# Cross-attention scores with keys on partitions: block-diagonal queries spread by DMA in place of four matmuls on block-diagonal keys

## What was changed

The keys-on-partitions scores take the transposed keys (KT, a plain copy that ScalarE adds after the four blocks) as weights and block-diagonal queries (QD) as the moving side, in one matmul of 512 columns. QD has two slots, filled from QT by four DMAs a row on SyncE's queue; KD has two slots in place of four. To make room, ON and OT have two slots, and the int weights of the FFN are loaded into the memory of HT.

```diff
+        KT = sb("KT", [128, GROUP, TILES, S], F32R)
+        QD, KD = (sb(n, [128, 2, TILES, 4, S], F32R) for n in ("QD", "KD"))
...
-        ON = sb("ON", [128, GROUP, C])
-        OT = sb("OT", [128, GROUP, S])
+        ON = sb("ON", [128, 2, C])
+        OT = sb("OT", [128, 2, S])
...
+        w_int = HT[:, :, 0:FF].bitcast(I32)
...  SyncE
+            def spread_q(L, n):
+                sp.wait_ge(L.q_sb, n + 1)
+                if n >= 2:
+                    sp.wait_ge(L.st_ps, TILES * (n - 1))
+                elif L is L1:
+                    sp.wait_ge(L0.st_ps, TILES * B)
+                for j in range(4):
+                    r = slice(32 * j, 32 * j + 32)
+                    sp.dma_start(QD[r, n % 2, :, j, :].bitcast(F32), QT[r, n % GROUP].bitcast(F32)).then_inc(L.qd_in[n % 2], 16)
+
+            sp.wait_ge(zeros, 2)
+            for L in (L0, L1):
+                next_ctx(L, 1)
+                for n in range(B):
+                    if n % GROUP == GROUP - 1:
+                        next_ctx(L, n // GROUP + 2)
+                    spread_q(L, n)
...  GpSimd, at the start
-            nc.gpsimd.memset(KD[:, 2:4].rearrange("p s t j k -> p (s t j k)").bitcast(F32), 0.0).then_inc(zeros, 1)
+            nc.gpsimd.memset(QD[:].rearrange("p s t j k -> p (s t j k)").bitcast(F32), 0.0).then_inc(zeros, 1)
...  TensorE
-                        nc.tensor.matmul(bank[S_BANK[n % 2]][:], QT[:, s, t, :], KD[:, s, t].rearrange("p j k -> p (j k)"),
+                        nc.tensor.matmul(bank[S_BANK[n % 2]][:], QT[:, s, t, :], KD[:, s % 2, t].rearrange("p j k -> p (j k)"),
...
                         if t == 0:
                             pe.wait_ge(L.mt_sb, GROUP * g + s + 1)
+                            pe.wait_ge(L.qd_in[s % 2], 64 * (GROUP // 2 * g + s // 2 + 1))
...
-                        for j in range(4):
-                            i = nc.tensor.matmul(dst[:, j * S:(j + 1) * S], KD[:, s, t, j, :], QT[:, s, t, :],
-                                                 start=False, stop=True, skip_group_check=True)
-                        i.then_inc(L.st_ps, 1)
+                        nc.tensor.matmul(dst[:], KT[:, s, t, :], QD[:, s % 2, t].rearrange("p j q -> p (j q)"),
+                                         start=False, stop=True, skip_group_check=True).then_inc(L.st_ps, 1)
...  ScalarE
                         act.wait_ge(L.k_ps, GROUP * g + s + 1)
+                        wait(act, L.s_ps, UNITS * g + TILES * (s - 1))
                         wait(act, L.st_ps, UNITS * (g - 1) + TILES * (s + 1))
                         nc.scalar.copy(*k_block(s, 0))
                         nc.scalar.copy(*k_block(s, 1))
...
                         nc.scalar.copy(*k_block(s, 2))
-                        nc.scalar.copy(*k_block(s, 3)).then_inc(L.k_sb, 1)
+                        nc.scalar.copy(*k_block(s, 3))
+                        nc.scalar.copy(KT[:, s].rearrange("p t k -> p (t k)"), bank[SIDE[1]][:]).then_inc(L.k_sb, 1)
```

More of the change, by code:

```diff
@@ L91, in build @@
         hmean = sb("hmean", [128, 2 * H])
-        w_int = sb("w_int", [128, 3, FF], I32)
         wgu = sb("wgu", [128, 2, FF])
@@ L116, in build @@
         QT = sb("QT", [128, GROUP, TILES, S], F32R)
-        KD = sb("KD", [128, GROUP, TILES, 4, S], F32R)
+        KT = sb("KT", [128, GROUP, TILES, S], F32R)
+        QD, KD = (sb(n, [128, 2, TILES, 4, S], F32R) for n in ("QD", "KD"))
         V = sb("V", [128, GROUP, H, 32])
@@ L217, in __init__ @@
                 self.k_sb = sem(f"{layer}_k_sb")
+                self.qd_in = [sem(f"{layer}_qd{n}_in") for n in range(2)]
                 self.s_ps = sem(f"{layer}_s_ps")
@@ L331, in _, with next_ctx @@
                 sp.dma_start(dst[:], a[n]).then_inc(wm_in, 16)
[L332 to L339, removed]
+            def next_ctx(L, g):
+                if g < GROUPS:
+                    sp.wait_ge(L.proj_ps, GROUP * g)
+                    load_ctx(L, g)
+                elif L is L0 and g == GROUPS:
+                    sp.wait_ge(L0.proj_ps, B)
+                    load_ctx(L1, 0)
+            def spread_q(L, n):
[14 more added lines that the diff above has]
+                    spread_q(L, n)
             with sp.Fori(0, GROUPS) as g:
@@ L352, in k_block @@
             r = slice(32 * j, 32 * j + 32)
-            return KD[r, s, :, j, :], bank[SIDE[1]][r, :].rearrange("p (t k) -> p t k", t=TILES)
+            return KD[r, s % 2, :, j, :], bank[SIDE[1]][r, :].rearrange("p (t k) -> p t k", t=TILES)
         def twice(src):
@@ L723, in step_on @@
                     pe.wait_ge(L.on_ready, GROUP * g + s + 1)
-                    nc.tensor.transpose(bank[M_BANK][:, M_ONT], ON[:, s, :], ident[:]).then_inc(L.ont_ps, 1)
+                    nc.tensor.transpose(bank[M_BANK][:, M_ONT], ON[:, s % 2, :], ident[:]).then_inc(L.ont_ps, 1)
                 def step_out(g, s):
                     pe.wait_ge(L.ot_sb, GROUP * g + s + 1)
-                    nc.tensor.matmul(bank[M_BANK][:, M_OUT], OT[:, s, :], wo[layer][:], start=True, stop=True)\
+                    nc.tensor.matmul(bank[M_BANK][:, M_OUT], OT[:, s % 2, :], wo[layer][:], start=True, stop=True)\
                         .then_inc(L.out_ps, 1)
@@ L980, in step_on @@
                     act.wait_ge(L.ont_ps, GROUP * g + s + 1)
-                    nc.scalar.copy(OT[:, s, :], bank[M_BANK][:, M_ONT]).then_inc(L.ot_sb, 1)
+                    nc.scalar.copy(OT[:, s % 2, :], bank[M_BANK][:, M_ONT]).then_inc(L.ot_sb, 1)
                 def group(g, extra):
@@ L1277, in step_o @@
                     dve.wait_ge(L.recip_done, GROUP * g + s + 1)
-                    V_.tensor_tensor(ON[:, s, :].rearrange("p (h d) -> p h d", d=D), o[:, :, 0:D],
+                    V_.tensor_tensor(ON[:, s % 2, :].rearrange("p (h d) -> p h d", d=D), o[:, :, 0:D],
                                      osum[:, s, :].unsqueeze(2).broadcast_to([128, H, D]), ALU.mult)\
@@ L1297, in attention @@
                 group(GROUPS - 1, more)
-            V_.memset(KD[:, 0:2].rearrange("p s t j k -> p (s t j k)").bitcast(F32), 0.0).then_inc(zeros, 1)
+            V_.memset(KD[:].rearrange("p s t j k -> p (s t j k)").bitcast(F32), 0.0).then_inc(zeros, 1)
             token_stats(L0, 0)
```

## What the kernel has to compute

```python
q = (query @ Wq.T).reshape(B, T, H, D).transpose(0, 2, 1, 3)
k = (key @ Wk.T).reshape(B, T, H, D).transpose(0, 2, 1, 3)
v = (value @ Wv.T).reshape(B, T, H, D).transpose(0, 2, 1, 3)
att = jnp.einsum('bhqd,bhkd->bhqk', q, k) * scale
att = jax.nn.softmax(att, axis=-1)
y = jnp.einsum('bhqk,bhkd->bhqd', att, v)
y = y.transpose(0, 2, 1, 3).reshape(B, T, C)
return y @ Wo.T
...
x = x + _L0_xattn_ref(_layernorm(x, axis=-1), ctx_1024, ctx_1024, ...)
x = x + _L0_ffn_ref(_layernorm(x, axis=-1), ...)
x = x + _L1_xattn_ref(_layernorm(x, axis=-1), ctx_1024, ...)   # adds biases, a norm per head, rope
x = x + _L1_ffn_ref(_layernorm(x, axis=-1), ...)
```

## Where the time went without the edit

| | |
|---|---|
| time, median of 3 | 581.12 us |
| profiled execution, its own time | 581.42 us |
| span of its profile | 579.6 us |
| mean granted TensorE clock | 0.906 of full |
| PE busy | 477.7 us (82%) |
| PE weight load busy | 385.9 us (67%) |
| VectorE busy | 424.9 us (73%) |
| ScalarE busy | 298.9 us (52%) |
| GpSimd busy | 144.6 us (25%) |
| chain that ended last | PE 42%, DVE 31%, issue 15%, ACT 6%, POOL 4% |

### One profiled run, no edit

The page is one execution under the profiler, slowest core; times in us unless marked ns, Lnnn a source line. Parts: engine busy times, 40 slices in busy tenths (PEclk is TensorE's granted clock), DMA queues, the critical chain, the costliest instruction groups (busy, mean ns, idle before and its releaser), DMA issues.

```text
span 579.6 us, 10979 instructions
## 1 busy us (share of the span) xinstructions
PE 477.7 (82%) x3850; PEld 385.9 (67%) x3850; DVE 424.9 (73%) x1150; ACT 298.9 (52%) x693; POOL 144.6 (25%) x135
## 2 busy tenths in 40 slices
PE   1699989899598886695996996899678988999687
PEld 1377767667476765474774775777577777887676
DVE  7486765666965888878778778787488898884644
ACT  1566866767642223654654664675445726538230
POOL 5100100000620031233033033010262633634500
PEclk9889999999787978597897897899888999999898
DMA  6400000000000000000000000000000000000000
GB/s 197 165 2 20 1 17 4 2 18 0 1 1 2 1 14 6 0 2 19 1 2 19 3 0 0 0 1 1 2 1 0 1 2 18 2 2 17 1 17 21
DMA packets 6090, 8.41 MB, mean 15 GB/s; under 512 B 2081, under 2 KB 3745, under 8 KB 5921
## 3 DMA queue, kind: packets, MB, share of 16 engines
q1 hardware_dynamic: 6048, 7.87, 4.1%
HBM read 6.82 MB, written 1.05 MB: 14 GB/s over the span
## 4 chain that ended last, share of the span: by engine, by line
PE 42%; DVE 31%; issue 15%; ACT 6%; POOL 4%; DVEq 0%; POOLq 0%; ACTq 0%
PE bank L699 5%; PE bank L671 4%; PE bank L710 4%; PE bank L867 4%; PE bank L686 3%; DVE negm L1260 3%; DVE XH L1143 3%; PE bank L696 3%; PE bank L719 2%; DVE TH L1556 2%; DVE QK L1154 2%; PE bank L811 2%; PE bank L813 2%; PE bank L812 2%; DVE wide L1440 2%
## 5 line engine op out<-in xcount | busy, mean ns | idle before, releaser
L1260 DVE TENSOR_REDUCE negm<-bank 128x4 bf16<-128x512 f32 x128 | 87.3, 687 | 26.9 <-PE bank L686 25.6
L970 ACT ACTIVATE P<-bank 128x512 f32<-128x512 f32 x128 | 76.6, 598 | 57.9 <-PE bank L699 54.9
L699 PE MATMUL bank<-QT,KD 128*128 128x128 f32 x512 | 85.8, 292 | 0.0
L686 PE MATMUL bank<-KD,QT 128*128 128x512 f32 x128 | 68.1, 538 | 18.4 <-DVE QT L1170 11.1
L699 PEld LDWEIGHTS bank<-QT,KD 128*128 128x128 f32 x512 | 71.0, 201 | 0.0
L710 PE MATMUL bank<-P,V 128*32 128x128 f32 x1024 | 56.1, 292 | 0.4
L696 PE MATMUL bank<-MT,sel 128*128 128x128 bf16 x512 | 52.5, 227 | 0.0
L671 PE MATMUL bank<-ident,QK 128*128 128x128 f32 x256 | 43.6, 327 | 10.3 <-issue 5.0
L811 PE MATMUL bank<-wqkv_hi,QK 128*128 128x384 f32 x128 | 48.8, 381 | 3.5 <-DVE wide L1438 3.1
L671 PEld LDWEIGHTS bank<-ident,QK 128*128 128x128 f32 x256 | 37.2, 172 | 13.9 <-DVE QK L1154 7.2
L812 PE MATMUL bank<-wqkv_lo,QK 128*128 128x384 f32 x128 | 45.5, 355 | 0.0
(11 more groups left out here) (196 smaller groups left out, 1034.4 us busy)
## 6 DMA issues: line engine op xcount, KB each, us to landing
CT<-ctx_dram SPq DMA_DIRECT2D x8, 256.0 KB, 3.1
wide<-wqkv_dram SPq DMA_DIRECT2D x1, 1536.0 KB, 6.6
X<-x_dram SPq DMA_DIRECT2D x4, 256.0 KB, 5.3
out_dram<-X SPq DMA_DIRECT2D x4, 256.0 KB, 2.0
wmo<-wmo_dram SPq DMA_DIRECT2D x1, 512.0 KB, 7.0
wkv<-wkv_dram SPq DMA_DIRECT2D x2, 128.0 KB, 3.2
w_int<-wg_dram SPq DMA_DIRECT2D x1, 192.0 KB, 5.4
w_int<-wu_dram SPq DMA_DIRECT2D x1, 192.0 KB, 5.1
```

Source lines behind the costliest of these rows:

```text
L686: nc.tensor.matmul(bank[S_BANK[n % 2]][:], QT[:, s, t, :], KD[:, s, t].rearrange("p j k -> p (j k)"), start=True, stop=True).then_inc(L.s_ ...
L699: i = nc.tensor.matmul(dst[:, j * S:(j + 1) * S], KD[:, s, t, j, :], QT[:, s, t, :], start=False, stop=True, skip_group_check=True)
L970: nc.scalar.activation(P[:, n % PRING, :], bank[ST_BANK[n % 2]][:], ACT.Exp, scale=SCORE_SCALE)\
L1260: V_.tensor_reduce(negm[:, s, 4 * t:4 * t + 4], bank[S_BANK[n % 2]][:].rearrange("p (j k) -> p j k", j=4), AX, ALU.max, negate=True).then_ ...
```

## Forecast, written ahead of the run

TensorE was taken to bound the first attention layer, TensorE and VectorE together the second. Gains of 15 and 4 us gave 581 - 15 - 4 = 562 us, range 549 to 574.

## Measured

The edit cost 0.61% of the run time.

| | before | after |
|---|---|---|
| time, median of 20 runs each | 580.28 us | 584.03 us |
| ratio | | 1.0061, 95% interval 1.0042 to 1.0081 |
| profiled execution, its own time | 581.42 us | 584.42 us |
| span of its profile | 579.6 us | 582.6 us |
| mean granted TensorE clock | 0.906 | 0.915 |

A forecast was written before the change was run, and what follows sets the result against it.

The forecast's parts named there:

- What one long matmul saves: Keys-on-partitions scores, both attention layers: one 512-column matmul replacing four saves 0.27 to 0.34 us a unit, about 19 us a layer.
- TensorE should stay the limit: Layer 0: with the fifth copy ScalarE has about 26.4 us of work in some 30.3 us; 15 of 19 us gained.
- Layer 1: 4 us forecast: Second attention layer: VectorE does not shrink and a row's key copies precede an exponential, so only 4 us are gained.
- The query spread is off the path: Query DMAs: 256 KB a row in four transfers may start about 7.7 us ahead of use, so they cost no time.
- The two key slots: Block-diagonal key buffer: its two slots wait for scores issued six units ahead, hence already done, so off the path.
- The way to a slower kernel: Spread over 8.7 us and longer key copy cost 51 us against 38 saved, about 594 us; chance of slower 0.08.

## Looking back

### Why the prediction was wrong

The prediction was 562 us, a gain of 15 us in the first cross-attention layer and 4 in the second; measured were 584.03 us against 580.28, 0.6% slower. The main cause: the copy of the transposed keys, which the long matmul needs, takes back about all that the long matmul saves. Without that copy the changed kernel took 575.52 us, 8.5 less; with four matmuls again in place of the long one it took 590.72 us, 6.7 more. Point by point:

- **What one long matmul saves: a step that failed, twice too large.** I priced the 512-column matmul at 0.23 us, the distance between two such matmuls in the FFN, and allowed 0.30. In its place, with the product with V behind it, it takes 0.41 us (92.28 to 92.69), against 0.57 for the four. The saving is 0.16 us a unit, at most 20 us over 128 units, not 38; the forecast gain of 19 us would have needed nearly all of it, and 6.7 arrived. What I missed is that the FFN distance belongs to a stream of equal matmuls: put ahead of the bf16 matmuls, the same matmul takes 0.24 us, and the time ahead of the product with V moves to whatever stands there. Taking out the semaphore wait between the two changed nothing (0.41 us, 584.16 us).
- **"TensorE should stay the limit" in layer 0, "with some late exponentials": the other step that failed.** Going by ScalarE's 87% load, I booked 4 of the layer's 19 us for all losses, the fifth copy (0.59 us a row) among them. The copies come in a block just where ScalarE also owes exponentials to TensorE, and the next scores wait for the keys. In one batch row compared between the two traces that wait grew from 0.27 to 1.31 us; over layer 0 it grew from 1.4 to 5.3 us, and was 3.0 with the copy left out. The 8.5 and the 6.7 us are differences of medians of a few runs (95% intervals from 570 to 579 us without the copy and from 586 to 595 with four matmuls), so the order of the two is less sure than that they are near each other, and the traces place only some 3 to 4 us of the 8.5, an estimate from three groups of layer 0 that are 1.0 to 1.3 us shorter without the copy; part of the rest goes with the clock: in the profiles 2.0 us lie behind both attention layers, at a clock of 0.93 with the copy and 0.95 without. In a steady group of layer 0 at full clock saving and cost cancel: 36.74 us before, 36.80 after, 38.31 with four matmuls again. In its first group they do not: 34.09 us before, 35.28 after, 33.98 without the copy.
- **The copy hurts by occupancy.** With the block-diagonal keys signalled ahead of the copy the kernel took 583.20 us: the scores' wait for the keys shrank from 5.3 to 2.9 us in layer 0, and the product with V waited 3.6 us, not 0.5, for ScalarE's copy of its output bank, which comes behind the copy of the keys.
- **Layer 1: 4 us forecast, none found.** The third of its four groups lasts 44.19 us before and 44.25 after, with 2.36 us less TensorE work, unchanged VectorE work (35.56 and 35.42 us) and the same clock (0.88). Even without the copy it lasted 44.40. I had said that VectorE shares the limit; having said it, I should have booked nothing. But there is no slack to give either: with the copy and four matmuls the second and third group lasted 45.00 and 46.51 us. The first group lasted 42.78 us before and 45.04 after, at a clock of 0.86 and 0.81; how much of that is the change's and how much the clock's is open.
- **The query spread is off the path: right.** The four transfers of a row take 3.9 us from first issue to the landing of the last (three times 0.63 us from issue to issue, 2.0 to land), and the last one lands 2.8 to 16.5 us ahead of its use. With 8 of the 128 transfers the time is 584.12 us.
- **The two key slots: right as far as seen.** In the list of what ScalarE waited for in the two layers, its wait ahead of the key copies is always for the transposes (11.5 us in all in layer 0), never for scores.
- **The way to a slower kernel** that I named put the longer key copy on the path with 0.6 us a row, and let TensorE wait 1 us a row for the spread. The copy's part came, at about half that price (8.5 us over 32 rows are 0.27 a row); the spread's did not. The kernel became slower by another way than the one named: a smaller saving and the copy.

What stays open: the added parts together cost 10.1 us beside the kernel before (four matmuls on the new layout), and if the copy costs the same 8.5 there, 1.6 are left for the rest: the two slots of ON, OT and KD and the start, which were not isolated. Nor was the granted clock. The lower stretch in layer 0 (77.7 to 81.1 us) comes right after TensorE was busy 5.12 of 6.00 us (70 to 76 us), but it was busy 5.01 of them in the kernel before, which has no lower stretch from 34 to 153 us. A steady group of layer 0 with such a stretch is about 1.5 us longer than one without: 38.36 and 36.80 us in the changed kernel, 38.35 and 36.77 with the wait ahead of the product with V taken out, 38.04 and 36.53 with the long matmul ahead of the bf16 ones. All seven profiles with the new layout have at least one between 70 and 150 us, in differing groups, and the single profile before has none. So the clock may hold part of the 3.75 us; one profile of the kernel before does not show it.

### What to carry to other kernels

Price a merged matmul by its distance to the instruction that will really follow it, not by a stream of equal ones. Where a helper engine's copies come in a block between a transpose and its use, ask of each added copy what waits behind the block, exponentials and bank copies included, before going by the engine's mean load. And where two engines share the limit, book nothing for relief of one of them: in layer 1 it gave nothing here.

### What the runs showed of the hardware

- At the full clock, a 512-column fp32r matmul takes 0.23 us to the next start in the FFN, 0.24 ahead of 128-column bf16 matmuls, and 0.41 ahead of the 32-column-wide fp32 product with V. In the last case the weight load starts only with the product itself, with or without a semaphore wait between; whether the fp32 type or the narrow tile does it was not tested. The Trainium skill, "TensorE: Matmul & The Clock Gate", section "Step-by-step: what each phase is for", says that the next tile's weights load while this tile's matmul runs, when the row groups do not conflict or the load goes to the background weight buffer. The FFN's trace agrees that such loads hide (0.23 us); for the product with V no load was hidden (0.41).
- The scores take 0.32 us to the next start even when a matmul of the same form follows; there a wait for an exponential stands between, but that this wait is the reason was not tested.
- ScalarE's copy of 512 columns from PSUM takes 0.59 us for 128 partitions (KT) and 0.57 us for 32 (a block of KD), so the four blocks together cost almost four times the one full copy.
- Granted clock: a stretch of 3.4 us at 1.2 GHz (77.7 to 81.1 us) goes with a group of layer 0 that lasts 38.36 us, where one at 2.4 GHz throughout lasts 36.80.
